# Maxima of eight experts' weights read from two places by turns, and three reorderings at the start of a 16-batch MLP kernel

**Profiler page.** The page is one execution under the profiler, slowest core; times in us unless marked ns, Lnnn a source line. Parts: engine busy times, 40 slices in busy tenths (PEclk is TensorE's granted clock), DMA queues, the critical chain, the costliest instruction groups (busy, mean ns, idle before and its releaser), DMA issues.

```text
span 1229.7 us, 26272 instructions
## 1 busy us (share of the span) xinstructions
PE 1206.0 (98%) x10284; PEld 1008.3 (82%) x10284; DVE 1064.8 (87%) x1426; ACT 767.5 (62%) x1026; POOL 4.6 (0%) x12
## 2 busy tenths in 40 slices
PE   9999989998999999999999999999999999999998
PEld 4456656767888888888888888888888888888887
DVE  6997778866999889889898899889898888999886
ACT  3756446655666657567566666657567666666652
POOL 0000000000000000000000000000000000000000
PEclk9999999999999999999999999999999999999999
DMA  7324442002012120121203012220211203012101
GB/s 274 103 105 152 163 163 70 35 15 89 35 35 70 68 69 34 68 63 41 68 34 102 35 34 68 69 68 35 71 65 34 68 35 103 34 34 69 69 35 36
DMA packets 38833, 86.78 MB, mean 71 GB/s; under 512 B 5872, under 2 KB 6128, under 8 KB 36208
## 3 DMA queue, kind: packets, MB, share of 16 engines
q1 hardware_dynamic: 37616, 77.63, 18.7%
q0 software_dynamic: 1152, 8.39, 1.9%
HBM read 69.22 MB, written 16.78 MB: 70 GB/s over the span
## 4 chain that ended last, share of the span: by engine, by line
PE 72%; DVE 8%; issue 3%; ACT 2%; DVEq 0%; ACTq 0%
PE banks L1593 12%; PE banks L1595 12%; PE banks L1594 12%; PE q_ps L1593 7%; PE q_ps L1594 7%; PE q_ps L1595 7%; PE out_ps L1593 5%; PE out_ps L1595 5%; PE out_ps L1594 5%; DVE h_ring L932 2%; DVE x_lo L932 1%; DVE x_max L918 1%; DVE u L1128 0%; DVE u L1130 0%; DVE u L1126 0%
## 5 line engine op out<-in xcount | busy, mean ns | idle before, releaser
L1593 PE MATMUL banks<-x_hi,w_hi 128*128 128x256 f16 (+1 forms) x1704 | 468.2, 275 | 10.1 <-ACT u L734 6.5
L1595 PE MATMUL banks<-x_hi,w_lo 128*128 128x256 f16 (+1 forms) x1704 | 468.2, 275 | 0.0
L1594 PE MATMUL banks<-x_lo,w_hi 128*128 128x256 f16 (+1 forms) x1704 | 468.2, 275 | 0.0
L932 DVE SCALAR_TENSOR_TENSOR h_ring<-u,scale,h_ring 128x1536 f16<-128x1536 f32 (+1 forms) x120 | 253.8, 2115 | 29.1 <-ACT h_ring L602 22.9
L712 ACT ACTIVATE kept<-banks 128x512 f32<-128x512 f32 x180 | 106.2, 590 | 178.5 <-PE banks L1595 178.5
L1593 PEld LDWEIGHTS banks<-x_hi,w_hi 128*128 128x128 f16 x1704 | 167.0, 98 | 41.5 <-ACT u L734 7.6
L1594 PEld LDWEIGHTS banks<-x_lo,w_hi 128*128 128x128 f16 x1704 | 167.1, 98 | 27.2 <-issue 0.3
L1595 PEld LDWEIGHTS banks<-x_hi,w_lo 128*128 128x128 f16 x1704 | 167.1, 98 | 22.3
L744 ACT ACTIVATE u<-u,b_sb,undo 128x512 f32<-128x512 f32 x120 | 91.1, 806 | 101.1 <-DVE u L1218 101.1
L1593 PE MATMUL q_ps<-h_ring,w_hi 128*128 128x256 f16 (+1 forms) x504 | 144.3, 286 | 0.0
L1594 PE MATMUL q_ps<-h_ring,w_hi 128*128 128x256 f16 (+1 forms) x504 | 144.2, 286 | 0.0
(11 more groups left out here) (181 smaller groups left out, 2081.4 us busy)
## 6 DMA issues: line engine op xcount, KB each, us to landing
out_dram<-x_raw SPq DMA_DIRECT2D x63, 256.0 KB, 2.4
x_raw<-x_dram SPq DMA_DIRECT2D x60, 256.0 KB, 4.1
t_sum<-w2o_dram SPq DMA_DIRECT2D x26, 512.0 KB, 3.7
t_sum<-we_dram SPq DMA_DIRECT2D x26, 512.0 KB, 4.4
h_ring<-we_dram POOLq DMA_DIRECT2D x8, 1024.0 KB, 5.1
h_ring<-w_dram SPq DMA_DIRECT2D x5, 1024.0 KB, 7.6
e_raw<-we_dram SPq DMA_DIRECT2D x3, 1024.0 KB, 4.8
t_sum<-w2p_dram SPq DMA_DIRECT2D x2, 1024.0 KB, 4.8
```

Of the source, the lines that this page charges most:

```text
L932: return nc.vector.scalar_tensor_tensor(to, of, s, hi, ALU.mult, ALU.subtract)
L1593: nc.tensor.matmul(ps, hi, v_hi, start=start, stop=False, skip_group_check=True)
L1594: nc.tensor.matmul(ps, hi, v_lo, start=False, stop=False, skip_group_check=True)
L1595: return nc.tensor.matmul(ps, lo, v_hi, start=False, stop=stop, skip_group_check=True)
```

**Timings so far.**

- median of 3 runs: 1233.74 us (1233.03 to 1235.73)
- the profiled execution's own time: 1231.52 us
- its span: 1229.7 us
- TensorE matmul busy: 1206.0 us, 98% of the span
- VectorE busy: 1064.8 us, 87%
- ScalarE busy: 767.5 us, 62%
- granted TensorE clock: 0.997

**Task.**

```python
# x (16, 512, 512), W1 (512, 2048), W2 (2048, 384), We (8, 2048, 128)
h = gelu(einsum('bni,ih->bnh', x, W1) + b1)
shared_x = einsum('bnh,ho->bno', h, W2) + b2
expert_x = einsum('bnh,bhp->bnp', h, We[indices]) + be[indices][:, None, :]
out = x + concatenate([shared_x, expert_x], axis=-1)
```

**Patch.**

- The eight experts' weights are loaded by turns into the two halves of `w2_sums`, with a semaphore for each half, so a load waits for the maximum before the last. The first writer of `w2_sums` after them, `w2_s_split` on ScalarE, now waits for all eight maxima.
- In step 0 of batch 2 the eighth maximum stands ahead of `w2_s_split` on VectorE instead of behind it. TensorE's total of the eight maxima moves from the end of step 0 to the end of step 1, `all_e_scales` goes behind it, and P3 of layer 2 waits for the scale.
- In step 2 of batch 1 the fourth maximum moves behind `x_top`, the maximum of the next batch's x.
- The fourth reload of W1 is issued ahead of the store of output tile 2 of batch 0.
- In batch 3 ScalarE's `s1_split(0)` moves from ahead of the gelus of step 0 to behind the first `keep` of step 1, and `s1_split(1)` from ahead of the gelus of step 2 to behind them.

```diff
         e_loaded = sem("e_loaded")
         b1_loaded = sem("b1_loaded")
         b2_loaded = sem("b2_loaded")
-        all_e_loaded = sem("all_e_loaded")
+        all_e_loaded = [sem("all_e_loaded_even"), sem("all_e_loaded_odd")]
         eh_loaded = sem("eh_loaded")
         be_loaded = sem("be_loaded")
...
             return t[:, d:d + n, 0:2, 2 * P:3 * P]
+        def all_e_raw(e):
+
+            raw = w2_sums[:, :, :, :, :, :].rearrange("p a d k j c -> p (a d k j c)").bitcast(F32)
+            return raw[:, (e % 2) * HID:(e % 2 + 1) * HID]
+
         def x_block(par, kh, nh):
             return x_raw[:, par, KH * kh:KH * (kh + 1), NH * nh:NH * (nh + 1)]
...
             store(0, 0, 0)
             store(0, 0, 1)
             reload_x(2, 0, 0)
+            reload_w1(3)
             store(0, 0, 2)
             reload_x(2, 0, 1)
-            reload_w1(3)
             store(0, 0, 3)
             reload_x(2, 0, 2)
...
             pool.wait_ge(w2_lo_done, D)
             for e in range(E):
-                if e > 0:
-                    pool.wait_ge(all_e_max_done, e)
-                nc.gpsimd.dma_start(place(0, 1), we[e]).then_inc(all_e_loaded, 16)
+                if e > 1:
+                    pool.wait_ge(all_e_max_done, e - 1)
+                nc.gpsimd.dma_start(all_e_raw(e), we[e]).then_inc(all_e_loaded[e % 2], 16)
         @block.scalar
...
                 act.wait_ge(ht_added, 4 * (D * (b - PLAIN) + d) + 4)
                 if d % 2 == 0:
-                    if isinstance(b, int) and b == PLAIN and d == 0:
-
-                        act.wait_ge(all_e_max_done, E)
-                    elif full(b) and not (first_full(b) and d == 0):
+                    if full(b) and not (first_full(b) and d == 0):
                         act.wait_ge(t_freed, 2 * (b - FULL) + d // 2)
                 nc.scalar.activation(h_ring[:, d % 2, 1, 0], u_flat(d), ACT.Copy,
...
             def w2_s_split(half):
                 act.wait_ge(w2_s_added, 4 * half + 4)
+
+                act.wait_ge(all_e_max_done, E)
                 nc.scalar.activation(w2_sums[:, 0, 2 * half:2 * half + 2].rearrange("p d k j c -> p (d k j c)"),
                                      w2_s_sum.rearrange("p g k n -> p (g k n)"), ACT.Copy, scale=w2_scale[:, :]
...
                 keep(b, 0, 2)
                 eh_split(b, 0)
                 ht_split(b - 1, 1 - par, 3)
+                gelus(b, par, 0)
+                last_gelus(b, par, 0)
+
+                keep(b, 1, 0)
                 if first_full(b):
                     s1_split(0)
-                gelus(b, par, 0)
-                last_gelus(b, par, 0)
-
-                keep(b, 1, 0)
                 h_split(b, par, 0)
                 es_split(b, 0)
...
                 keep(b, 2, 1)
                 ht_split(b, par, 1)
                 keep(b, 2, 2)
+                gelus(b, par, 2)
+                last_gelus(b, par, 2)
+
                 if first_full(b):
                     s1_split(1)
-                gelus(b, par, 2)
-                last_gelus(b, par, 2)
-
                 keep(b, 3, 0)
                 h_split(b, par, 2)
...
             def all_e_tops_of(*experts):
                 for e in experts:
-                    dve.wait_ge(all_e_loaded, 16 * e + 16)
-                    top(all_e_max[:, e:e + 1], place(0, 1)).then_inc(all_e_max_done, 1)
+                    dve.wait_ge(all_e_loaded[e % 2], 16 * (e // 2) + 16)
+                    top(all_e_max[:, e:e + 1], all_e_raw(e)).then_inc(all_e_max_done, 1)
             def all_e_scales():
...
                     s_split(1)
                     e_top(b)
                 if w2_s:
+                    all_e_tops_of(7)
                     w2_s_split(0)
-                    all_e_tops_of(7)
                 c12(b, 0)
                 if sums:
...
                 c11(b, 1)
                 h_split(b, 0, par)
                 e_scales(b, par)
-                if w2_s:
-                    all_e_scales()
                 add_ht(b, 0)
                 mix(b - 1, 1 - par, 0)
...
                 if sums:
                     all_e_tops_of(1)
+                if w2_s:
+                    all_e_scales()
                 mix(b - 1, 1 - par, 2)
                 mix_c12(b - 1, 1 - par)
...
                 if sums:
                     s_split(3)
                 c12(b, 2)
+
+                if loads is not None:
+                    x_top(b + 1, 1 - par, loads)
                 if sums:
                     all_e_tops_of(3)
-
-                if loads is not None:
-                    x_top(b + 1, 1 - par, loads)
                 c11(b, 3)
                 h_split(b, 2, par)
...
                         if d == 0:
                             pe.wait_ge(e_scaled, b + 1)
+                            pe.wait_ge(all_e_scaled, 1)
                         elif d == 1:
                             pe.wait_ge(x_scaled, b + 2)
...
                         unit += 1
                 if d == 0 and not full(b):
                     e_total(b)
-                    if b == PLAIN:
-                        pe.wait_ge(all_e_max_done, E)
-                        total(all_e_tops, all_e_max[:, :]).then_inc(all_e_all_done, 1)
+                if d == 1 and isinstance(b, int) and b == PLAIN:
+                    pe.wait_ge(all_e_max_done, E)
+
+                    pe.wait_ge(e_scaled, b + 1)
+                    total(all_e_tops, all_e_max[:, :]).then_inc(all_e_all_done, 1)
             def first_batch():
```

More of the change, by code:

```diff
@@ L758, in full_batch @@
                 ht_split(b - 1, 1 - par, 3)
-                if first_full(b):
-                    s1_split(0)
                 gelus(b, par, 0)
@@ L764, in full_batch @@
                 keep(b, 1, 0)
+                if first_full(b):
+                    s1_split(0)
                 h_split(b, par, 0)
```

**Estimate beforehand.** TensorE, busy for 98% of the span, bounds the kernel, so only its ended waits count. 4.7 + 6.5 = 11.2 us, less a few tenths, off 1233.7 gives 1222.5, say 1223 us, between 1219.5 and 1228.5.

**Effect.** Faster: a run takes 1.0% less time than it did.

The kernel after takes 1222.19 us (median of 4 runs, 1221.48 to 1223.01). The kernel before took 1234.74 us in the same comparison. The ratio is 0.9898, 95% interval 0.9881 to 0.9916, so about 12.5 us of 1234.7 are gone. The profiled execution took 1223.01 us.

What follows compares the result with a forecast made beforehand.

Steps and rivals of the forecast that it cites:

- the s1 splits: Batch 3: with the gelus ahead of s1_split on ScalarE, TensorE's two waits for its bank go, all 6.5 us counted.
- The two places: Step 0 of batch 2: the expert's load is there, VectorE's 2.45 us idle and TensorE's 1.63 us for c22 go.
- The maximum of x in batch 1: Batch 1: with x's maximum first and W1 landing earlier, the total of x no longer waits: 2.4 us.
- Step 0 of batch 2: There 1.63 us go, 3.16 us only in part; P1 starts at 175.0 instead of 179.7, with a new gelu wait of 2.5 us.
- the rest: Everything before P1 of batch 2, step 0: 4.7 us in all, with batch 1's 2.4 us and the 1.63 us for c22.
- The way to the other side: W1's megabyte delays the next x, then c11 and c12 in batches 2 and 3: over 11 us back, 1237 us; slower: 0.03.

**Why the prediction was right, and where two errors cancelled.**

The forecast was 1223 us, faster, and 1222.2 us were measured. The direction and most of the waits were read rightly; the sum was as close as it is because a gain left out (the clock, about 3.5 us) and a loss left out (a delayed load, about 5 us) were of about the same size. That they cancelled was luck.

**The main cause, the s1 splits: right, but sized 3.5 us too small.** The step: in batch 3 ScalarE held the gelu that frees TensorE's bank behind s1_split, which waited for VectorE; with the gelus ahead, the two waits of TensorE, 6.5 us, go. They went, and this is the main cause of the measured gain: with only the two s1 splits moved the kernel took 1224.0 us against 1233.9 us, 10.0 us less (interval 6.7 to 12.2), of 12.5 us for the whole change. The term was read from idle time alone. Behind each of the two waits TensorE had run part of the next 4 us at 1.2 instead of 2.4 GHz (mean granted clock 0.70 and 0.88 in the 8 us around the end of the first wait, 0.95 over the 70 us of batch 3, against 1.00 without the waits), and that is 3.5 us more. The trace of the kernel before shows it, and the forecast left it out.

**The two places: the loads are there in time, but their price was left out.** The step: with two places the expert's load is there and VectorE's idle time goes, at no cost. The first half held: no maximum of the eight waited for its load. The second half failed. GpSimd now issues 2 MB where it issued 1 MB, just ahead of the 1 MB of weights and the bias for batch 1. The last of that pair landed at 94.9 us instead of about 91.4, and TensorE stood 3.2 us for the maximum and ran 1.7 us slower behind it. With only the second load held back until that maximum was taken, the kernel took 1217.0 us, 5.2 us less than the kernel after, and the wait was gone. That load is therefore the cause. The profile before showed the danger: VectorE already idled 0.38 us for this load, and TensorE had about nothing to spare behind it.

How 1 MB more on GpSimd's queue delays a load on SyncE's can be read from the DMA packets. The weights themselves landed only 1.0 us later (7.1 to 8.1 us from issue to landing); it was the 0.5 KB bias behind them that landed 3.4 us later (6.9 to 10.3 us). It moves in packets of 4 bytes, one for each of 128 partitions. From 91 to 93 us GpSimd's queue moved 90 packets, 0.72 MB, and SyncE's 87 packets, 0.06 MB. In the kernel before, where no load of GpSimd was left, 160 packets of under 512 B passed in 1 us. The Trainium skill, "DMA: Bandwidth & Descriptors", "Queues, rings and completion order", states that a DMA engine takes turns between the queues that have work, a packet at a time. The trace agrees: 87 packets passed against 90. With the bias issued first, it landed early and the weights at 95.1 us instead, and nothing was won (1223.2 us). That the number of packets is what makes the bias late is read from these traces; no run changed it.

**The maximum of x in batch 1: the wait went, for another reason.** The step: the wait of 2.4 us goes because x's maximum comes ahead of the fourth expert's and W1 lands earlier. It went, but with the second load held back and both of these orders put back as they were, no wait came (1218.1 us; x's maximum ready at 138.7 us, used at 139.3 us). VectorE's 2.95 us of waiting for the fourth expert's load, which the two places end, were enough. That the two new orders help at all is not shown; they were put back only together with the held load.

**Step 0 of batch 2: right.** The step: the 1.63 us for c22 go, and of 3.16 us behind the eighth maximum only part is won, since w2_s_split now waits for that maximum and puts 3.9 us ahead of TensorE's product P1, with a new wait of about 2.5 us; P1 starts at 175.0 us. Measured: 3.9 us, and a wait of 2.57 us. P1 started at 179.9 us in the kernel after, since batch 1 had lost 3.2 + 1.7 = 4.9 us before it, and at 174.7 us with the load held back. With the gelus ahead of w2_s_split that wait went, but waits of 1.0 and 0.9 us for the next results took its place, and the kernel took 1221.1 us, no difference that can be told from the kernel after.

**The sum.** The forecast gave 6.5 us to the s1 splits and 4.7 us to the rest. Measured alone they are worth 10.0 and 3.3 us. Without the collision of the loads the rest is worth 1224.0 - 1217.0 = 7.0 us, and 5.2 us of that are lost to it. Much of what separates these figures from the idle time is the clock. The kernel before had spans of 1229.8 to 1230.3 us in its executions with a mean granted clock of 0.997, and of 1235.1 and 1235.3 us in those with 0.992. Span times mean clock is an estimate of the span at the full clock, good to about 1 us, since the clock is given to a thousandth. The medians of this product are:

| | span x clock, us |
|---|---|
| kernel before | 1226.4 |
| the two s1 splits alone | 1219.7 |
| all but the s1 splits | 1222.7 |
| the whole change | 1216.8 |
| the whole, second load held back | 1213.8 |

By this estimate the s1 splits are worth 6.7 us without the clock, against 6.5 us of idle time in the forecast; the other 3.3 of their 10.0 us are clock. The rest alone is worth 3.7 us, the whole 9.6 us, and holding the load back 3.0 us more, about the length of the wait that it ends. Without the collision the rest comes to 1219.7 - 1213.8 = 5.9 us, and to 1219.6 - 1215.7 = 3.9 us between the two profiled executions, which have a clock of 1.000 and 0.999. The forecast's 4.7 us lie between the two, and no closer figure can be given.

**The way to the other side** (W1's megabyte delaying the next x) did not happen: from 125 to 310 us the kernel after shows no wait of TensorE for x's maximum, c11 or c12. A megabyte did delay another load, but it was an expert's, and 30 us earlier.

**What to carry to other kernels.**

A second buffer lets two loads start at once; before it is added, look at what is issued within the next few microseconds and how long the engines can wait for that. Look at the small loads too: here the last to land was one of 0.5 KB that moves as 128 packets. The trace of the kernel before already showed a wait of 0.38 us there. When an idle stretch of TensorE like these (2.6 to 3.6 us) is removed, ask the trace for the granted clock behind it and count that too, but as a range. And when a change has several parts, put back those that seem to explain a wait: here, with the load held back, two of them could be put back and the wait stayed away.

**What the runs showed of the hardware.**

The clock does not fall behind every wait of the same length. The wait of 2.57 us in batch 2 was the same in five kernels. It was followed by a clock of 0.96 over 160 to 200 us in three of them (the kernel after, the one with the s1 splits put back, the one with the old orders), and of 1.00 in two (the load held back, the bias first). In batch 1 a wait of 3.2 us brought 0.76 and 0.81 in the next two stretches of 4 us, one of 2.5 us brought 0.57 in one such stretch, and waits of 3.0 and 3.6 us in two other kernels brought none. The kernel before had a wait of 3.2 us in batch 2 and a clock of 1.00 there. The kernel with the bias first ran at 1219.97 us in the execution with a mean clock of 0.999, and at 1223.1 to 1225.1 us in its other three, with 0.996 and 0.997. The Trainium skill, "TensorE: Matmul & The Clock Gate", Part 1, says of the start of a kernel that the number of matmuls at the low clock differs from run to run of the same kernel. The traces show the same in the middle of one, by these numbers. So the clock's part of a gain differs from execution to execution, and a comparison of two profiled executions can be off by as much as it: the profiled ones of this change differ by 8.5 us, the medians by 12.5 us.

A load of 0.5 KB issued right behind 1 MB landed 0.3 us after it (91.4 and 91.1 us) when no other queue had work left, and 2.7 us after it (94.9 and 92.2 us) while another queue was moving a megabyte. In those 2.7 us its small packets passed almost one for one with the other queue's packets of 8 KB. Issued first it landed at about 89.6 us, and the megabyte behind it at 95.1 us.
